# Moving the gate product and the low part of x for z from GpSimd to VectorE in a Mamba-2 block with a box-filter layer

## The chip, the cores and the metric

The program runs on all 8 NeuronCores of one Trainium2 chip. Each core takes one of 8 images of 64x64 pixels and 384 channels, and no core talks to another. The metric is the device time in microseconds (us) of the slowest core. TensorE, VectorE (DVE in the profile), ScalarE (ACT) and GpSimd (POOL) run each an instruction list of its own, SyncE (SP) issues the DMAs; all are ordered by semaphores alone.

## The reference, cut to what matters

For each image, `x` being 4096 tokens of 384 channels:

```
g  = group_norm(x)
z, xBC, dt = split(g @ W_in)                    # 768, 768 + 16 + 16, 12 columns
xBC = silu(depthwise_conv3x3(xBC) + b)          # B, C: 16 states; x: 12 heads of 64
y   = ssd(x * dt, -exp(A_log) * dt, B, C) + D * x
y   = layer_norm(y) * gamma + beta
x   = x + (y * silu(z)) @ W_out                 # layer 0
x   = x + num / den of box sums of group_norm(x) # layer 1
```

Two lines of this matter here. One is `y * silu(z)`, the gate, once for each of 32 blocks of 128 tokens. The other is `g @ W_in` in its z columns: the kernel multiplies in a rounded float type, and so splits `g` into a high part (the rounded value) and a low part (the rest), and sums three products.

## The kernel before, in words

**Stages.** Load and group norm; set-up (splits of the weights, softplus of dt, first tile's projections and convolution); the scan over 8 tiles of 8 image rows (512 tokens), each in 4 slots i = 0 to 3 of 128 tokens, so 32 slots s = 4t + i; a tail; a second group norm; layer 1, in 32 slots of its own.

**The order of work is written out by hand.** Each engine has a `slot` function that the scan calls 32 times, and it runs its list in that order, waiting wherever a semaphore asks. Slot s of the engines:

- TensorE transposes the conv output of slot s (L697 to L702), in odd slots does the last third of a z projection (`z_proj`, L567), sums the decays for three groups of heads (L724) with an x projection (`in_proj`, L528) between the second and third, then in even slots two thirds of a z projection and in odd slots the output projection (`out_proj`, L580) of the half tile before, then transposes the scaled C (L732) and the normed y of slot s - 1 (L589), and builds y in `y_sums`: the direct part (L670), the part of the state (L675), and the mixed part (L682), which waits for `mix`. The state's product (L762) closes the slot.
- VectorE adds output projections to the residual (`add_out`, L1158), works through the taps of the next tile's convolution (`conv`, L1130), shared out over the slots by the table `CONV_PARTS` in four parts each, makes `bc_m`, `bc_scaled` and `x_dt` from the transposes, multiplies the decays (`mix`, L1293), then waits for the state's product, masks it (`gained`, L1304), updates the state (L1308) and takes the layer norm's sums of `y_sums` (L1316 to L1324). In slot i = 2 a third of `CONV_PARTS` comes behind the state's update, and `x_low` (L1094), the low part of x for the x projection, ahead of it.
- ScalarE takes the exponentials of the decays, norms y of slot s - 1 (`y_norm`), copies the scaled C, spreads the state, in odd slots takes the high part of x for z (`xz_high`), then scales and shifts the transposed y (`y_scale`, into `y_affine`), and does silu of z and of the conv. `y_scale` of a slot waits until the gate has read the one before.
- GpSimd masks the sums for the decays (`mask_decays`, L436, two instructions for each group of heads, each released by a sum on TensorE that frees the buffer), takes the small power of the layer norm (`ln_root`, L408 and L410), in odd slots the low part of x for z (`xz_low`, L423, 128x768), and multiplies silu(z) by `y_affine` in place (`gate_rows`, L418, 128x768).

**Who waits for the two steps that the change touches.** `xz_lo` is read by TensorE in the z projections of the next even slot. The gate of slot s - 1 is computed in slot s; the output projection of slot s needs the gates up to slot s - 2, and `last_out(0)`, the first half of the last output projection, the gate of slot 30; `last_out(1)` needs that of slot 31.

**The tail.** Behind slot 31, VectorE does `add_out(7, 0, 1)`. Its count in `out_added` lets SyncE load the residual of the last half tile into `xres` (L367) and behind it the constants of the group norm (L373), and frees `proj[1]` for `last_out(1)` (L777). VectorE adds `last_out(0)` and `last_out(1)` to that residual (L1334), takes statistics, and the second group norm begins.

Of the kernel before, what the change touches and what calls it, by code (L numbers as in the profile page):

```python
# [27 lines left out]
F32 = mybir.dt.float32  # L28
F32R = mybir.dt.float32r
ALU = mybir.AluOpType  # L30
# [3 lines left out]
P = 128  # L34
# [10 lines left out]
TILES = H // ROWS  # L45
SUBS = TT // P
NSUB = TILES * SUBS
HALF = TT // 2
# [30 lines left out]
Z_PARTS = ZC // 2  # L79
# [12 lines left out]
START = 4  # L92
# [30 lines left out]
def build(nc, A):  # L123
    with ExitStack() as ctx:
# [34 lines left out]
        xb = sb("xb", P, KC, (H + 1) * W)  # L159
# [23 lines left out]
        gate = sb("gate", P, 2, ZC, HALF)  # L183
# [3 lines left out]
        xz_hi = sb("xz_hi", P, KC, HALF, dtype=F32R)  # L187
        xz_lo = sb("xz_lo", P, KC, HALF, dtype=F32R)
# [31 lines left out]
        y_affine = sb("y_affine", P, ZC, P)  # L220
# [54 lines left out]
        xz_hi_ready = sem("xz_hi_ready")  # L275
        xz_lo_ready = sem("xz_lo_ready")
# [19 lines left out]
        z_stored = sem("z_stored")  # L296
        out_projected = sem("out_projected")
        out_added = sem("out_added")
        x1_stats = sem("x1_stats")
        x_transposed = sem("x_transposed")  # L300
        x_transposed_read = sem("x_transposed_read")
# [18 lines left out]
        state_added = sem("state_added")  # L320
        y_stats = sem("y_stats")
        y_var = sem("y_var")
        y_rstd = sem("y_rstd")
# [61 lines left out]

        @block.gpsimd
        def _(e):
            for counted in (y_rstd, l1_out, rows_gated):
                e.sem_inc(counted, START)
            e.memset(conv_in[:], 0.0)  # L390
            e.memset(xb[:, :, H * W:(H + 1) * W], 0.0)
            e.memset(bc_in[:], 0.0)
            e.memset(state_diag[:], 0.0)
            e.memset(state[:], 0.0).then_inc(buffers_cleared, 1)
            e.memset(minus_half[:], -0.5).then_inc(minus_half_set, 1)
            e.memset(tiny[:], TINY).then_inc(tiny_set, 1)
            e.wait_ge(minus_half_set, 1)

            def root(n):

                e.wait_ge(gn_step, n * GN_STEPS + GN_STEPS)
                e.tensor_tensor(g_rstd[:], g_var[:], minus_half[:], ALU.pow).then_inc(gn_rstd, 1)

            def ln_root(sp):

                e.wait_ge(y_var, sp + 1)
                e.wait_ge(y_normed, START + sp)
                e.tensor_tensor(ln_rs[:, 0:1], ln_vm[:, 0:1], minus_half[:, 0:1], ALU.pow).then_inc(y_rstd, 1)  # L408
                e.wait_ge(y_rstd, START + sp * 2 + 1)
                e.tensor_tensor(ln_rs[:, 1:2], ln_vm[:, 1:2], ln_rs[:, 0:1], ALU.mult).then_inc(y_rstd, 1)  # L410

            def gate_rows(sp, t, i):

                h = i // 2
                e.wait_ge(y_scaled, START + sp + 1)
                e.wait_ge(z_stored, START + (t * 2 + h) * Z_PARTS + 3)
                v = gate[:, h, :, (i % 2) * P:(i % 2 + 1) * P]
                e.tensor_tensor(v, v, y_affine[:], ALU.mult).then_inc(rows_gated, 1)  # L418

            def xz_low(n):  # L420

                e.wait_ge(xz_hi_ready, n + 1)
                e.tensor_tensor(xz_lo[:], xb[:, :, n * HALF:(n + 1) * HALF], xz_hi[:].bitcast(F32),  # L423
                                ALU.subtract).then_inc(xz_lo_ready, 1)

            root(0)
            e.wait_ge(consts_loaded, 16 * len(CONSTS))
            e.tensor_tensor(d_diag[:], ident[:].unsqueeze(1).to_broadcast([P, ZC, P]),
                            d_chan[:].unsqueeze(2).to_broadcast([P, ZC, P]), ALU.mult).then_inc(d_diag_ready, 1)

            def mask_decays(n):

                e.wait_ge(decay_summed, START + n - 1)
                for part, src in enumerate((a_hi[:].bitcast(F32), a_lo[:])):
                    a = src[:, n * HG:(n + 1) * HG]
                    e.affine_select(a_tri[:, n % 2, part].rearrange("p (h l) -> p h l", h=HG),  # L436
                                    a.unsqueeze(2).to_broadcast([P, HG, P]), pattern=[[0, HG], [1, P]], base=0,
                                    channel_multiplier=-1, compare_op=ALU.is_ge, fill=0.0).then_inc(a_tri_ready, 1)


            added = 0
            for n, c in enumerate(FIRST_POOL):
                acc = conv_out[:, 0, c]
                e.wait_ge(conv_first_tap, c + 1)
                for tap in range(1, TAPS):
                    e.wait_ge(conv_first_tile_product, n * (TAPS - 1) + tap)
                    if added:
                        e.wait_ge(conv_first_tile_added, added)
                    e.tensor_tensor(acc, acc, x_dt[:, tap % 2, 0:TT], ALU.add).then_inc(conv_first_tile_added, 1)
                    added += 1  # L450
                if n == 0:
                    e.wait_ge(softplus_step, SP_STEPS)
                    for j in range(2):
                        mask_decays(j)

            def slot(t, u, i, first=False, top=False, left=0):
                s = t * SUBS + i
                mask_decays(s * NG + 2)
                if not first:
                    ln_root(s - 1)  # L460
                if s + 1 < NSUB:
                    for j in range(2):
                        mask_decays((s + 1) * NG + j)
                if i % 2 == 1 and s + 1 < NSUB:
                    xz_low((s + 1) // 2)
                if not first:
                    gate_rows(s - 1, t if i else t - 1, (i - 1) % SUBS)

            walk_scan(slot)
            ln_root(NSUB - 1)  # L470
            gate_rows(NSUB - 1, TILES - 1, SUBS - 1)
            root(1)

            def l1_add(q, t, i):

                total = num_den[q % L1_BUFFERS][:, 0]
                e.wait_ge(l1_reciprocal, q + 1)
                e.tensor_tensor(total, total, rec[:, i % 2], ALU.mult).then_inc(l1_terms, 1)
                e.wait_ge(out_stored[i], START + t * 16)
                e.wait_ge(l1_terms, q + 1)  # L480
                e.tensor_tensor(out_b[:, i], total, x1_t[q % L1_BUFFERS], ALU.add).then_inc(l1_out, 1)

            def l1_slot(t, u, i, stages=3, last=False):
                if stages > 2:
                    l1_add(t * SUBS + i - 2, t if i >= 2 else t - 1, (i - 2) % SUBS)

            walk_layer1(l1_slot)
            end = TILES
            for i in (SUBS - 2, SUBS - 1):
                l1_add((end - 1) * SUBS + i, end - 1, i)  # L490
# [593 lines left out]

        @block.vector
        def _(e):
            for counted in (l1_x_ready, state_added, x_transposed_read, out_added):
                e.sem_inc(counted, START)

            def x_low(tile):  # L1090
# [26 lines left out]
            def conv(t, u, pair, lo, hi, first=None):  # L1117


                first = 2 * pair if first is None else first  # L1120
                at = t * TPT + pair * TPP
                for n in range(lo, hi):
                    tap, c = n // 2 + 1, first + n % 2
                    if n < 2:
                        e.wait_ge(conv_first_tap, t * XC + c + 1)
                    else:
                        e.wait_ge(conv_tap, at + n - 1)
                    dy, dx = tap // 3, tap % 3
                    acc = conv_out[:, u, c].rearrange("p (r w) -> p r w", w=W)
                    e.scalar_tensor_tensor(out=acc, in0=conv_in[:, c, dy:ROWS + dy, dx:dx + W],  # L1130
                                           scalar=w_conv[:, c, tap:tap + 1], in1=acc,
                                           op0=ALU.mult, op1=ALU.add).then_inc(conv_tap, 1)

            def bc_conv(t):

# [115 lines left out]
            def slot(t, u, i, first=False, top=False, left=0):  # L1251
# [3 lines left out]
                def conv_part(n):  # L1255
                    if left:
                        for pair, lo, hi in CONV_PARTS[i][n]:
                            if pair == BCP:
                                bc_conv(t + 1)
                            else:  # L1260
                                conv(t + 1, 1 - u, pair, lo, hi)
# [36 lines left out]
                    x_low(t + 2)  # L1298
                if i != 2:
                    conv_part(3)  # L1300

                e.wait_ge(state_product, START + s + 1)
                e.wait_ge(state_added, START + s)
# [3 lines left out]
                for j in range(SJ):  # L1307
                    ins = e.scalar_tensor_tensor(out=state[:, j], in0=state[:, j], scalar=e_all[:, s, j:j + 1], in1=gained[:, j],  # L1308
                                                 op0=ALU.mult, op1=ALU.add)
                ins.then_inc(state_added, 1)  # L1310
                if i == 2:
                    conv_part(3)

# [11 lines left out]

            walk_scan(slot)
            end = TILES
            add_out(end - 1, 0, 1)

            e.wait_ge(residual_loaded[1], end * 16)  # L1330
# [107 lines left out]
```

## Time and profile before

| | |
|---|---|
| median of 3 runs | 915.1 us (914.72 to 996.83) |
| profiled execution | 915.67 us, slowest core's span 913.9 us |
| cores' spans in it | 910.7 to 913.9 us, mean granted TensorE clock 0.961 to 0.965 |
| load, group norm, set-up | 0 to about 145 us (with slot 0 of the scan) |
| rest of the scan | about 145 to 762 us |
| tail and second group norm | about 762 to 788 us |
| layer 1 | about 788 to 914 us |
| TensorE matmul busy | 812.8 us, 89% |
| VectorE busy | 735.5 us, 80% |
| ScalarE busy | 557.4 us, 61% |
| GpSimd busy | 387.8 us, 42% |

Times inside the kernel are counted from the span's start on core 0, the slowest. The profiled execution's own time is 1.8 us above its span (what lies round it) and 0.6 us above the median. A duration of one VectorE instruction contains a part that overlaps the next: in rows that merge several instructions, the merged time divided by their number is nearer to what one of them takes of the engine.

### The profile page before, as it was taken

How to read it: one execution, taken by the hardware profiler on the slowest of the kernel's cores; microseconds unless marked ns; L12 is line 12 of the kernel's file. 1: busy time of each engine (PE TensorE's matmuls, PEld its weight loads, DVE VectorE, ACT ScalarE, POOL GpSimd, SP SyncE). 2: the span in 40 equal slices, each digit the busy share in tenths (PEclk: the TensorE clock that was granted, in tenths of full speed). 3: DMA queues.
4: the chain of work that ended last, by engine and by line, in shares of the span. 5: the costliest groups of instructions: out<-in, count | busy, mean ns of one | idle time of the engine just before them, and what ended most of it. 6: DMA issues, size and time to landing. Idle time of an engine off the chain costs nothing.

```text
span 913.9 us, 15114 instructions; the slowest of 8 cores (910.7 to 913.9 us)
## 1 busy us (share of the span) xinstructions
PE 812.8 (89%) x5690; PEld 698.5 (76%) x5690; DVE 735.5 (80%) x1128; ACT 557.4 (61%) x1080; POOL 387.8 (42%) x397
## 2 busy tenths in 40 slices
PE   0394398999999999999999999999999898699996
PEld 0242286888888888888888888888878787599995
DVE  4689889979889898989888898989895431378996
ACT  0145547685766776576766766675755553188885
POOL 2119226345444444444453455344534521046655
PEclk9997599999999999999999999999999998699998
DMA  8600000000000000000000000000000000001111
GB/s 264 209 1 0 1 1 1 1 19 1 18 1 19 1 19 18 2 18 2 18 1 18 1 19 17 3 19 1 18 1 19 18 1 23 16 35 66 57 53 70
DMA packets 17911, 24.42 MB, mean 27 GB/s; under 512 B 2832, under 2 KB 14128, under 8 KB 17584
## 3 DMA queue, kind: packets, MB, share of 16 engines
q1 hardware_dynamic: 17840, 23.46, 8.3%
q8 instruction: 46, 0.75, 0.4%
q14 instruction: 25, 0.20, 0.1%
HBM read 17.16 MB, written 6.29 MB: 26 GB/s over the span
## 4 chain that ended last, share of the span: by engine, by line
PE 63%; DVE 25%; issue 3%; SPq 3%; ACT 3%; DMA 1%; POOL 1%; DVEq 0%; POOLq 0%; ACTq 0%
DVE conv_out L1130 12%; PE proj L580 10%; PE proj L528 8%; PE proj L567 8%; PE y_sums L682 7%; PE turned L803 5%; PE y_sums L670 3%; PE y_sums L675 3%; PE ring L724 3%; PE ring L813 3%; DVE bc_acc L1149 3%; PE y_sums L813 2%; PE turned L589 2%; PE turned L697 2%; SPq L360 2%
## 5 line engine op out<-in xcount | busy, mean ns | idle before, releaser
L1130 DVE SCALAR_TENSOR_TENSOR conv_out<-conv_in,w_conv,conv_out 128x512 f32<-128x512 f32 x368 | 324.6, 945 | 0.0
L436 POOL TENSOR_SCALAR_AFFINE_SELECT a_tri<-a_hi 128x512 fp32r<-128x512 f32 x96 | 77.0, 802 | 180.0 <-PE ring L724 180.0
L418 POOL TENSOR_TENSOR gate<-gate,y_affine 128x768 f32<-128x768 f32 x32 | 79.3, 2477 | 120.4 <-ACT y_affine L843 120.4
L580 PE MATMUL proj<-gate,w_out 128*128 128x256 f32 x540 | 127.2, 386 | 0.0
L580 PEld LDWEIGHTS proj<-gate,w_out 128*128 128x128 f32 x540 | 101.4, 192 | 13.5
L682 PEld LDWEIGHTS y_sums<-x_dt,mix 128*128 128x128 f32 x768 | 97.7, 191 | 14.2 <-DVE mix L1293 5.8
L682 PE MATMUL y_sums<-x_dt,mix 128*128 128x64 f32 x768 | 96.5, 269 | 2.1 <-DVE mix L1293 2.1
L843 ACT ACT_TABLE_LOAD x66 | 84.7, 1283 | 2.5 <-PEq L1430 1.3
L1304 DVE TENSOR_TENSOR gained<-ring,pair_mask 96x256 f32<-96x256 f32 x32 | 13.4, 418 | 88.5 <-PE ring L762 88.5
L843 ACT ACTIVATE gate<-proj 128x512 f32<-128x512 f32 x48 | 28.4, 592 | 86.2 <-PE proj L567 86.2
L436 POOL TENSOR_SCALAR_AFFINE_SELECT a_tri<-a_lo 128x512 fp32r<-128x512 f32 x96 | 81.0, 843 | 0.0
L843 ACT ACTIVATE mix<-ring 128x512 f32<-128x512 f32 x96 | 53.7, 592 | 32.6 <-PE ring L724 32.6
L843 ACT ACTIVATE y_affine<-turned,chan 128x128 f32<-128x128 f32 x192 | 70.2, 462 | 1.0 <-PE turned L589 1.0
L1293 DVE TENSOR_TENSOR mix<-mix,bc_m 128x512 f32<-128x512 f32 x96 | 66.1, 740 | 5.1 <-ACT mix L843 5.0
L724 PE MATMUL ring<-a_tri,after_r 128*128 128x512 f32 x192 | 59.4, 419 | 8.4 <-ACT mix L843 5.5
L423 POOL TENSOR_TENSOR xz_lo<-xb,xz_hi 128x768 fp32r<-128x768 f32 x15 | 33.2, 2210 | 79.0 <-ACT xz_hi L843 79.0
L843 ACT ACTIVATE cs<-ring 96x256 f32<-96x256 f32 x32 | 12.2, 381 | 71.4 <-PE ring L732 71.4
L567 PE MATMUL proj<-xz_hi,w_z_hi 128*128 128x256 f32 x288 | 54.1, 296 | 0.0
L803 PE MATMUL turned<-xres,conv_out 128*128 128x128 f32 x384 | 50.2, 282 | 0.4 <-ACT conv_out L843 0.4
L843 ACT ACTIVATE conv_out<-proj 128x384 f32<-128x384 f32 x86 | 36.3, 493 | 22.1 <-PE proj L794 22.1
L567 PE MATMUL proj<-xz_hi,w_z_lo 128*128 128x256 f32 x288 | 49.7, 280 | 0.0
L567 PE MATMUL proj<-xz_lo,w_z_hi 128*128 128x256 f32 x288 | 49.6, 280 | 0.0
(172 smaller groups left out, 1810.5 us busy)
## 6 DMA issues: line engine op xcount, KB each, us to landing
xb<-in_x SPq DMA_DIRECT2D x8, 768.0 KB, 13.3
xres<-in_x SPq DMA_DIRECT2D x16, 384.0 KB, 4.0
out<-gate SPq DMA_DIRECT2D x32, 192.0 KB, 1.9
gate<-in_w_xbc SPq DMA_DIRECT2D x1, 1152.0 KB, 11.2
w_out<-in_w_out SPq DMA_DIRECT2D x1, 1152.0 KB, 10.6
x_dt<-in_w_z SPq DMA_DIRECT2D x2, 384.0 KB, 6.4
y<-in_w_z SPq DMA_DIRECT2D x1, 384.0 KB, 7.8
xres<-in_band_c SPq DMA_DIRECT2D x1, 220.5 KB, 2.7
```

The costliest lines, as they stand in the source:

```text
L418: e.tensor_tensor(v, v, y_affine[:], ALU.mult).then_inc(rows_gated, 1)
L436: e.affine_select(a_tri[:, n % 2, part].rearrange("p (h l) -> p h l", h=HG), a.unsqueeze(2).to_broadcast([P, HG, P]), pattern=[[0, HG], [1 ...
L528: mm = e.matmul(proj[0][:], w[:, k, c * P:(c + 1) * P], x[:, k], start=(n == 0 and k == 0), stop=(n == len(parts) - 1 and k == KC - 1))
L567: mm = e.matmul(proj[1][:, c * HALF:(c + 1) * HALF], w[:, k, (2 * q + c) * P:(2 * q + c + 1) * P], x[:, k], start=(n == 0 and k == 0), sto ...
L580: mm = e.matmul(proj[1][:, n * HALF:(n + 1) * HALF], w_out[:, k, m * P:(m + 1) * P], gate[:, h, k], start=(k == 0), stop=(k == ZC - 1))
L682: return e.matmul(y_sums[:, h // (HEADS // 2), at:at + HD], mix[:, h // HG, (h % HG) * P:(h % HG + 1) * P], x_dt[:, i % 2, h * HD:(h + 1) ...
L724: mm = e.matmul(ring[j % 2], after_r[:], a_tri[:, (s * NG + j) % 2, part], start=(part == 0), stop=(part == 1))
L803: mm = e.matmul(turned[:, n, k * P:(k + 1) * P], src[:, i % 2, k * P:(k + 1) * P], band, start=True, stop=True)
L813: mm = e.matmul(l1_sums(i)[:, n, BAND_LO[k]:BAND_HI[k]], src[:, i % 2, k * P:(k + 1) * P], band_c[:, k, 0:BAND_HI[k] - BAND_LO[k]], start= ...
L843: return e.activation(out, in_, func, **kw)
L1130: e.scalar_tensor_tensor(out=acc, in0=conv_in[:, c, dy:ROWS + dy, dx:dx + W], scalar=w_conv[:, c, tap:tap + 1], in1=acc, op0=ALU.mult, op1 ...
L1293: e.tensor_tensor(v, v, bc_m[:].unsqueeze(1).to_broadcast([P, HG, P]), ALU.mult).then_inc(mix_ready, 1)
```

## The change

VectorE gets `gate_rows` and `xz_low` as functions of its own with unchanged operands, and GpSimd loses both. In VectorE's slot, `xz_low` stands in odd slots ahead of the wait for the state's product, and `gate_rows` behind the state's update and ahead of what is left of the slot (in i = 2 a part of the convolution, then the layer norm's sums). The last `gate_rows`, for slot 31, stands behind the scan and ahead of `add_out(end - 1, 0, 1)`.

```diff
@@ gpsimd
-            for counted in (y_rstd, l1_out, rows_gated):
+            for counted in (y_rstd, l1_out):
                 e.sem_inc(counted, START)
...
-            def gate_rows(sp, t, i):
-
-                h = i // 2
-                e.wait_ge(y_scaled, START + sp + 1)
-                e.wait_ge(z_stored, START + (t * 2 + h) * Z_PARTS + 3)
-                v = gate[:, h, :, (i % 2) * P:(i % 2 + 1) * P]
-                e.tensor_tensor(v, v, y_affine[:], ALU.mult).then_inc(rows_gated, 1)
-
-            def xz_low(n):
-
-                e.wait_ge(xz_hi_ready, n + 1)
-                e.tensor_tensor(xz_lo[:], xb[:, :, n * HALF:(n + 1) * HALF], xz_hi[:].bitcast(F32),
-                                ALU.subtract).then_inc(xz_lo_ready, 1)
...
                 if s + 1 < NSUB:
                     for j in range(2):
                         mask_decays((s + 1) * NG + j)
-                if i % 2 == 1 and s + 1 < NSUB:
-                    xz_low((s + 1) // 2)
-                if not first:
-                    gate_rows(s - 1, t if i else t - 1, (i - 1) % SUBS)
 
             walk_scan(slot)
             ln_root(NSUB - 1)
-            gate_rows(NSUB - 1, TILES - 1, SUBS - 1)
             root(1)
@@ vector
-            for counted in (l1_x_ready, state_added, x_transposed_read, out_added):
+            for counted in (l1_x_ready, state_added, x_transposed_read, out_added, rows_gated):
                 e.sem_inc(counted, START)
...
+            def gate_rows(sp, t, i):
+            # body as above
+            def xz_low(n):
+            # body as above
...
                 if i != 2:
                     conv_part(3)
+                if i % 2 == 1 and s + 1 < NSUB:
+                    xz_low((s + 1) // 2)
 
                 e.wait_ge(state_product, START + s + 1)
                 e.wait_ge(state_added, START + s)
...
                 ins.then_inc(state_added, 1)
+                if not first:
+                    gate_rows(s - 1, t if i else t - 1, (i - 1) % SUBS)
                 if i == 2:
                     conv_part(3)
...
             walk_scan(slot)
             end = TILES
+            gate_rows(NSUB - 1, end - 1, SUBS - 1)
             add_out(end - 1, 0, 1)
```

## Rows read from the trace of the kernel before

**Rows 1.** Busy time of two engines, share of the span, instructions.

```profile
PE 812.8 (89%) x5690; PEld 698.5 (76%) x5690; DVE 735.5 (80%) x1128; ACT 557.4 (61%) x1080; POOL 387.8 (42%) x397
```

**Rows 2.** Busy time by stretch: PE, PEld, DVE, ACT, POOL, clock, DMA.

```profile
145.00:170.00 25.00, 24.00 (x194) 19.49 (x193) 24.54 (x35) 18.48 (x37) 10.62 (x11) 0.93 0.01 2
170.00:665.00 495.00, 492.38 (x3415) 421.61 (x3414) 439.31 (x756) 334.53 (x647) 224.08 (x228) 1.00 0.04 11
665.00:775.00 110.00, 98.07 (x674) 85.66 (x675) 53.45 (x114) 56.02 (x110) 38.26 (x46) 0.96 0.05 13
```

**Rows 3.** Who waited for whom, 145 to 775: us in total, times, longest.

```profile
DVE gained L1304 <- PE ring L762: 85.0, 23, 7.9
...
PE ring L724 <- ACT mix L843: 5.5, 3, 1.8
...
PE y_sums L682 <- DVE mix L1293: 2.1, 6, 0.4
```

**Rows 4.** Groups by line, GpSimd, 145 to 775: count, busy, mean, idle before.

```profile
L418 POOL TENSOR_TENSOR gate<-gate,y_affine 128x768 f32<-128x768 f32 x32 | 79.3, 2477 | 120.4 <-ACT y_affine L843 120.4
...
L423 POOL TENSOR_TENSOR xz_lo<-xb,xz_hi 128x768 fp32r<-128x768 f32 x15 | 33.2, 2210 | 79.0 <-ACT xz_hi L843 79.0
```

**Rows 5.** Timeline of VectorE, set-up: start, us, instruction.

```profile
49.11 0.95 DVE L1187 TENSOR_TENSOR xz_lo<-xb,xz_hi 128x768 fp32r<-128x768 f32 x1
...
50.85 1.82 DVE L1190 TENSOR_TENSOR w_z_lo<-x_dt,w_z_hi 128x768 fp32r<-128x768 f32 x2
```

**Rows 6.** Timeline of VectorE, slot 18 (i = 2) and its neighbours.

```profile
487.24 5.20 DVE L1130 SCALAR_TENSOR_TENSOR conv_out<-conv_in,w_conv,conv_out 128x512 f32<-128x512 f32 x6
...
490.37 0.74 DVE L1130 SCALAR_TENSOR_TENSOR conv_out<-conv_in,w_conv,conv_out 128x512 f32<-128x512 f32 x1
...
494.17 4.97 DVE L1130 SCALAR_TENSOR_TENSOR conv_out<-conv_in,w_conv,conv_out 128x512 f32<-128x512 f32 x5
...
500.73 0.41 DVE L1304 TENSOR_TENSOR gained<-ring,pair_mask 96x256 f32<-96x256 f32 x1
```

**Rows 7.** Timeline of GpSimd, slot 18.

```profile
488.82 1.08 POOL L436 TENSOR_SCALAR_AFFINE_SELECT a_tri<-a_lo 128x512 fp32r<-128x512 f32 x1
495.20 2.06 POOL L418 TENSOR_TENSOR gate<-gate,y_affine 128x768 f32<-128x768 f32 x1 [5.30 <-ACT y_affine L843]
```

**Rows 8.** Timeline of TensorE, slots 18 and 19, idle time in brackets.

```profile
493.09 1.10 PE L682 MATMUL y_sums<-x_dt,mix 128*128 128x64 f32 x8 [0.35 <-DVE mix L1293]
...
498.04 0.64 PE L762 MATMUL ring<-x_dt,bc_scaled 128*32 128x128 f32 x12
...
510.73 0.38 PE L580 MATMUL proj<-gate,w_out 128*128 128x256 f32 x1
511.22 0.31 PE L732 MATMUL ring<-ident,bc_scaled 128*96 128x128 f32 x1
```

**Rows 9.** Timeline of TensorE, slot 2.

```profile
152.23 0.63 PE L724 MATMUL ring<-a_tri,after_r 128*128 128x512 f32 x1 [1.00 <-DVE gained L1304]
```

**Rows 10.** Timelines of TensorE, VectorE, GpSimd and SyncE's queue, the tail.

```profile
761.78 4.29 PE L777 MATMUL proj<-gate,w_out 128*128 128x128 f32 x36
...
771.43 6.97 PE L777 MATMUL proj<-gate,w_out 128*128 128x128 f32 x36 [4.17 <-POOL gate L418]
...
762.36 0.61 DVE L1308 SCALAR_TENSOR_TENSOR state<-state,e_all,gained 96x128 f32<-96x128 f32 x2
...
764.32 0.41 DVE L1158 TENSOR_TENSOR xb<-proj,xres 128x256 f32<-128x256 f32 x1
...
768.35 0.56 DVE L1334 TENSOR_TENSOR xb<-proj,xres 128x384 f32<-128x384 f32 x1 [3.15 <-DMA xres<-in_x]
...
769.58 1.80 POOL L418 TENSOR_TENSOR gate<-gate,y_affine 128x768 f32<-128x768 f32 x1 [4.27 <-ACT y_affine L843]
...
764.76 0.54 SPq L367 DMA_DIRECT2D xres<-in_x  x1
```

**Rows 11.** Busy time by stretch, as in Rows 2: the last output projection.

```profile
771.40:778.50 7.10, 6.97 (x36) 6.78 (x36) 0.06 (x1) 0.00 (x0) 0.00 (x0) 0.60 0.00 0
```

More of the change, by code:

```diff
@@ L1132, in conv @@
                                            op0=ALU.mult, op1=ALU.add).then_inc(conv_tap, 1)
+            def gate_rows(sp, t, i):
+                h = i // 2
+                e.wait_ge(y_scaled, START + sp + 1)
+                e.wait_ge(z_stored, START + (t * 2 + h) * Z_PARTS + 3)
+                v = gate[:, h, :, (i % 2) * P:(i % 2 + 1) * P]
+                e.tensor_tensor(v, v, y_affine[:], ALU.mult).then_inc(rows_gated, 1)
+            def xz_low(n):
+                e.wait_ge(xz_hi_ready, n + 1)
+                e.tensor_tensor(xz_lo[:], xb[:, :, n * HALF:(n + 1) * HALF], xz_hi[:].bitcast(F32),
+                                ALU.subtract).then_inc(xz_lo_ready, 1)
             def bc_conv(t):
```

## The prediction, made before the changed kernel was run

> **What bounds the kernel now.** Busy shares first: VectorE has 80%, TensorE 89%, so VectorE looks like the second narrowest engine, and it is about to get 47 more instructions [rows 1]. Then the stretches: from 170 to 665 us, the body of the scan, TensorE's matmuls cover 492.38 of 495 us while VectorE has 439.31 [rows 2]. TensorE's instruction list is the pace there, and only its 2.6 us of gaps can be gained. Then the waits: VectorE stood idle 85.0 us, 23 times, for the state's product, 3.7 us each; TensorE waited for VectorE's `mix` 2.1 us in 6 waits, one for each slot i = 2 of tiles 1 to 6 (slots 6 to 26), and 5.5 us for ScalarE [rows 3]. The latter lie in the last slots, behind a table load, with VectorE idle; the change leaves them alone. So the question in the scan is not how much VectorE work comes or goes, but what reaches TensorE's wait in i = 2.
>
> **What one moved instruction costs VectorE.** On GpSimd the gate takes 2.48 us and the low part 2.21 [rows 4]. VectorE did the same low part once in the set-up in 0.95 us, and two of its shape in 1.82 [rows 5]; so one overlaps the next by 0.08 and takes 0.87 of the engine. For 32 + 15 instructions that is 41 us. Bounds for the gate, which VectorE never did: 0.87, and, if a mask of GpSimd stands beside it, 0.39 more (next paragraph). I take 0.87: in slot 18 it would run from 483.5 to 484.4, and the first mask there came at 484.6.
>
> **What VectorE gets back.** A tap of the convolution alone takes 0.74 [rows 6], so five take 5 x 0.74 - 4 x 0.08 = 3.38. The five beside the gate of slot 18 took 4.97 [rows 6, 7]: 1.59 us lost to one GpSimd product. The six taps from 487.24 should take 4.04 and took 5.20; GpSimd masks ran beside the first of them until 489.90 [rows 6, 7], three masks for 1.16 us, 0.39 each. So a moved product that stood beside taps frees 1.59 and costs 0.87. The Trainium skill's page GPSIMD Engine Reference, section Key points, says that GpSimd shares its SBUF interfaces with VectorE and contends with instructions that have two SBUF inputs; this trace agrees, by the 1.59.
>
> **Part 1: the gate behind the state's update, slots i = 2.** In i = 1 VectorE is on time for the product, so the gate's 0.87 goes in full onto what follows: layer norm sums, `x_dt`, six taps, `mix`. TensorE reaches its wait 0.35 before `mix` is there [rows 8]. Relief: with the taps 0.87 later, one of the three masks is over before they start; 0.39 back. The stall grows by 0.87 - 0.39 = 0.48, in 6 slots **+2.9 us**. Bounds: no relief, +0.87 each, +5.2; all three masks clear, -0.29 each, -1.7. I take one mask, as GpSimd's start there is set by its own earlier masks and by the small power, which moves by 0.1 only.
>
> **Part 2: the rest of i = 2 and i = 3.** VectorE no longer shares with the gate on GpSimd (-1.59), so it comes to the product, for which it was 500.73 - 498.68 = 2.05 late [rows 6, 8], 1.1 earlier; then its own gate, +0.87: `x_dt` of i = 3 is ready 0.2 earlier than before, against a TensorE that is 0.48 later. The gap of 0.11 ahead of L732 [rows 8], in five tiles, goes: **-0.5 us** (bounds: 0 and -0.5).
>
> **Part 3: i = 0, i = 1, and the low part.** `xz_low` comes ahead of the wait for the product in odd slots, whose idle time [rows 3] holds 0.87. Were that cover gone, it would cost 0.87 in 15 slots, 13 us. Behind its wait for ScalarE's high part stands the state's update, but GpSimd got that high part 5 us ahead of VectorE's reaching the place. The gate's wait for `y_affine` has the same kind of cover: in slot 18 GpSimd started on it at 495.20 [rows 7], VectorE would at about 500.5. Readers: the z projection of the next slot comes 8 us later, the output projection reads gates a slot older. ScalarE's scaling waits for the gate before, also a slot old. The layer norm's numbers come 0.87 later, but GpSimd takes them up behind its masks, and ScalarE's norm stands behind the third exponential: covered by about 1 us, at 0. In i = 0 and i = 1 `x_dt` and `mix` are 2.6 us or more ahead of TensorE; 0.87 changes nothing. Cost: 0.
>
> **Part 4: start of the scan.** TensorE waits 1.00 us in slot 2 for `gained` of slot 1 [rows 9]. There both GpSimd products stand beside VectorE work. -1.59 twice, +0.87 for `xz_low`: `gained` comes up to 2.3 earlier, and the gap goes: **-1.0 us** (bounds 0 and -1.0). The granted clock averages 0.93 from 145 to 170 [rows 2], which is 25 x 0.07 / 0.5 = 3.5 us at 1.2 GHz instead of 2.4; if that stretch goes with the gap, another -1.7. I leave it out of the sum and in the range.
>
> **Part 5: the tail.** `last_out(0)` started at 761.78 with its gate long done, and took 4.29 [rows 10]. Now gate 30 follows the state's update, 762.97 [rows 10] + 0.87 = 763.8, so `last_out(0)` runs from 763.9 to 768.2, and the transposes of y behind it, before at 766.4, go 1.8 later. ScalarE's scaling, and so gate 31, moves from 769.58 to 771.4 [rows 10]. It takes 0.87 instead of 1.80, done at 772.3. But `add_out(7, 0, 1)`, at 764.32 before, now stands behind it [rows 10], and `last_out(1)` waits for its count: 0.41 more, 772.7 against 771.43: **+1.3 us**. The residual's DMA moves from 764.76 [rows 10] to 772.7; VectorE had it at 768.35, 3.6 after the issue, so now at 776.3, ahead of the end of `last_out(1)`, 779.7. Hidden, with 3.4 us to spare; the constants' DMAs behind it too. `last_out(1)` ran 6.97 us at a granted clock of 0.60, where `last_out(0)` took 4.29 [rows 10, 11]: a clock that stays up gives -2.7, one at half all through 2 x 4.29 - 6.97 = +1.6. Tail: -1.4 to +2.9.
>
> **Sum.** 2.9 - 0.5 - 1.0 + 1.3 = +2.7 us on the profiled 915.67, which is 918.4; the median lay 0.6 below that, so 917.8.
>
> **Rivals.**
> - **Slower, the block does not come back.** If the 1.59 is given back by waits elsewhere (the masks falling on other taps), i = 2 costs the full 0.87 and the next gate puts 0.87 more on `x_dt` of i = 3, which had no margin: 6 x 1.74 = +10.4, tail +2.9: 915.1 + 13.3, about 928. It decides from the point where the freed time in i = 2 is under 0.87 us. For it: VectorE is without idle time there. Against: 1.59 in every such slot.
> - **Faster, VectorE's gaps all close.** All masks clear in i = 2: its stalls vanish (-2.1), -0.5, -1.0, clock -1.7, tail 0: 915.1 - 5.3, about 910. For it: the 47 products on GpSimd do block. Against: the gate stands exactly on the path to `mix` of i = 2.
> - **VectorE paces the scan.** Then 47 x (1.59 - 0.87) = -33 us, about 882. TensorE's 2.6 us of gaps in 495 speak against it. The Trainium skill's GPSIMD Engine Reference, section Engine selection, gives elementwise work to VectorE because GpSimd is about twice as slow with two inputs; the trace agrees on the durations, 2.48 and 2.21 against 0.95, and by that rule alone one would expect this rival's gain.
> - **Every gate lands on the path.** 28 slots x 0.87 + 1.3 = +26, about 941. The idle 3.7 us in 23 slots speak against it. If stalls of 0.8 us also pulled the clock down, as the 1.00 in slot 2 may have, it would get near.
>
> **How the numbers follow.** Forecast case 0.65, with its own range 913 to 924; block not given back 0.12; gaps closed 0.15; VectorE paces 0.03; every gate on the path 0.05. The range 911 to 926 takes in the forecast's bounds, with one or two clock falls of 1.7 us each, and part of both small rivals; it leaves about 0.2 outside. The two outer rivals alone pass 2% (under 896.8 or over 933.4), about what a measurement can tell: faster 0.03, same 0.92, slower 0.05.
>
> **What would show it.** Taps of about 0.74 where GpSimd's products stood, none above 2 us; the L682 wait in i = 2 at about 0.8 instead of 0.35; no gap in slot 2; gates of 0.95 on VectorE; `last_out(0)` starting at 2 us behind the state's product, `last_out(1)` 1.3 later counted from there, and the residual landing before it ends. Wrong would make it: gate instructions over 1.3 us, a new TensorE wait in i = 0 or i = 1, a wait of VectorE for `y_affine`, or a changed clock in layer 1.

## The result: 0.25% faster, and the profile after

The changed kernel takes 912.81 us in the median of 10 runs, against 914.79 for the kernel before on the same chip; the ratio is 0.9975, with a 95% interval of 0.9965 to 0.9985. So it is 2.0 us faster, where 2.7 us slower was forecast. The profiled execution took 910.69 us, the quickest of the ten; eight lie between 911.9 and 913.3. Some medians here count executions in which the cores of one die ran at a lower clock (976.29 us is one of the ten); the ratios leave them out.

The head of the page of the kernel after, then its VectorE groups of the scan (busy and mean duration; idle time before):

```profile
span 908.8 us, 15114 instructions; the slowest of 8 cores (906.9 to 908.8 us)
...
PE 805.4 (89%) x5690; PEld 694.2 (76%) x5690; DVE 733.1 (81%) x1175; ACT 556.3 (61%) x1080; POOL 261.0 (29%) x350
```

```profile
L1111 DVE SCALAR_TENSOR_TENSOR conv_out<-conv_in,w_conv,conv_out 128x512 f32<-128x512 f32 x313 | 229.4, 796 | 0.0
...
L1121 DVE TENSOR_TENSOR gate<-gate,y_affine 128x768 f32<-128x768 f32 x32 | 30.3, 947 | 5.8 <-ACT y_affine L824 5.8
```

VectorE has 47 instructions more and is busy 2.4 us less than in [rows 1]. A gate of 0.95 us took the place of one of 2.48 on GpSimd [rows 4]. On core 0, 19 of VectorE's 368 taps took over 2 us before, and none does now. TensorE is busy 7.4 us less, for the same 5690 matmuls: its clock stood lower for less time, and that turned out to be where the result comes from.

**The slot the prediction was about.** VectorE in slot 18 of the kernel after, answering [rows 6]:

```profile
481.27 0.95 DVE L1121 TENSOR_TENSOR gate<-gate,y_affine 128x768 f32<-128x768 f32 x1
...
485.88 4.66 DVE L1111 SCALAR_TENSOR_TENSOR conv_out<-conv_in,w_conv,conv_out 128x512 f32<-128x512 f32 x6
...
492.27 3.39 DVE L1111 SCALAR_TENSOR_TENSOR conv_out<-conv_in,w_conv,conv_out 128x512 f32<-128x512 f32 x5
```

The gate costs what was forecast. The five taps that stood beside GpSimd's gate take 3.39 instead of 4.97. The six taps ahead of `mix` take 4.66 instead of 5.20: 0.54 came back, 0.39 was forecast. TensorE's total wait for `mix` in slots i = 2 is this row of the waits, 170 to 662 us, beside the 2.1 of [rows 3]:

```profile
PE y_sums L663 <- DVE mix L1288: 4.1, 6, 0.7
```

**Slot 27, which the change hardly touches.** TensorE, first in the kernel before, then after (idle time in brackets):

```profile
667.77 1.08 PE L724 MATMUL ring<-a_tri,after_r 128*128 128x512 f32 x4
670.68 0.73 PE L724 MATMUL ring<-a_tri,after_r 128*128 128x512 f32 x2 [1.83 <-ACT mix L843]
671.25 7.03 PE L580 MATMUL proj<-gate,w_out 128*128 128x256 f32 x24
```

```profile
668.92 0.73 PE L705 MATMUL ring<-a_tri,after_r 128*128 128x512 f32 x2 [1.82 <-ACT mix L824]
669.49 5.34 PE L561 MATMUL proj<-gate,w_out 128*128 128x256 f32 x24
```

Both stand idle the same 1.8 us, for the same reason. Behind it 24 matmuls take 7.03 us before and 5.34 after. A table of stretches has the reason; these rows are of core 1, before and then after (columns as in [rows 2], the granted clock third from the end):

```profile
662.00:676.00 14.00, 12.17 (x74) 10.10 (x73) 13.61 (x29) 6.36 (x10) 4.83 (x9) 0.88 0.01 2
```

```profile
660.00:674.00 14.00, 12.18 (x82) 10.34 (x81) 12.45 (x27) 6.35 (x10) 4.54 (x8) 1.00 0.00 1
```

A mean of 0.88 over 14 us is 3.4 us at 1.2 GHz instead of 2.4, and costs 1.7 us. In the profiled execution of before this fall is in slot 27 of all eight cores, in that of after on none.

**Where the 5.3 us between core 0's two spans (913.9 and 908.6 us) went**, from the ends of the last matmul of each slot (L762 before, L743 after), core by core. They are distances between rows in the traces of all eight cores. Figures are before -> after.

| stretch | before | after | cores' difference |
|---|---|---|---|
| slot 2 | 17.6 (18.2 where the clock fell) | 16.4 | -1.2 to -1.9 |
| slots i = 2, 6 of them | 97.3 | 99.4 | +2.1 |
| slots i = 3, 6 of them (to slot 23) | 144.5 to 144.8 | 142.9 | -1.5 to -1.8 |
| slot 27 | 23.4 | 21.7 | -1.7 |
| start of last_out(1) behind the product | 9.6 | 10.7 | +1.1 |
| duration of last_out(1) | 7.0 (6.5 on core 1) | 5.9 | -1.1 (-0.6) |
| from its end to layer 1's first matmul | 11.2 (10.5 on core 1) | 10.5 | -0.7 (0) |
| slots i = 0 and i = 1 of tiles 1 to 6, slots 28 to 31 | | | 0 (but for one core's fall before) |

The rest is layer 1, from 0.9 us shorter to 1.0 longer by core, and the set-up, which no step of the change touches and which differs by over 2 us between cores of one execution. The waits of the scan and the tail come to about +0.2 us in sum, the stretches in which only the clock differs (slot 27, last_out(1), the way to layer 1) to -3.5.

That is one execution of each kernel. Over all executions that the ratios count, the granted clock, averaged over the cores, is 0.963 for the kernel before (14 executions, beside the first four experiments) and 0.969 for the changed kernel (10), and the cores' spans average 911.1 and 908.4 us. So the clock differs between the two kernels in general, and not only in the two traces. It also tells the cores of the changed kernel apart: those at 0.966 ended at 910.4 us on average, those at 0.970 at 907.3.

### The profile page after: what moved, and what is told of

It is laid out like the page before. It is cut to its first block, busy times and chain, and to the rows that moved or that the text cites. A ratio compares the mean times of both kernels' runs of the same rounds, so it can differ in the third digit from the quotient of the medians.

```text
span 908.8 us, 15114 instructions; the slowest of 8 cores (906.9 to 908.8 us)
## 1 busy us (share of the span) xinstructions
PE 805.4 (89%) x5690; PEld 694.2 (76%) x5690; DVE 733.1 (81%) x1175; ACT 556.3 (61%) x1080; POOL 261.0 (29%) x350
## 4 chain that ended last, share of the span: by engine, by line
PE 69%; DVE 14%; issue 8%; SPq 3%; POOL 2%; ACT 1%; DMA 1%; DVEq 0%; POOLq 0%; ACTq 0%
PE proj L561 11%; PE proj L509 9%; PE proj L548 9%; PE y_sums L663 8%; DVE conv_out L1111 7%; PE turned L784 5%; PE ring L705 3%; PE y_sums L651 3%; PE y_sums L656 3%; PE ring L794 3%; PE y_sums L794 2%; PE turned L678 2%; POOL a_tri L422 2%; PE ring L743 2%; PE turned L570 2%
## 5 line engine op out<-in xcount | busy, mean ns | idle before, releaser
L1111 DVE SCALAR_TENSOR_TENSOR conv_out<-conv_in,w_conv,conv_out 128x512 f32<-128x512 f32 x368 | 284.7, 838 | 0.0
L422 POOL TENSOR_SCALAR_AFFINE_SELECT a_tri<-a_hi 128x512 fp32r<-128x512 f32 x96 | 65.8, 685 | 483.0 <-PE ring L705 483.0
L422 POOL TENSOR_SCALAR_AFFINE_SELECT a_tri<-a_lo 128x512 fp32r<-128x512 f32 x96 | 77.7, 809 | 0.0
L1288 DVE TENSOR_TENSOR mix<-mix,bc_m 128x512 f32<-128x512 f32 x96 | 63.8, 717 | 3.4 <-ACT mix L824 3.2
L509 PE MATMUL proj<-x_hi,w_xbc_hi 128*128 128x512 f32 x126 | 39.5, 423 | 10.5 <-ACT conv_in L824 10.5
L651 PEld LDWEIGHTS y_sums<-d_diag,conv_out 128*128 128x128 f32 x384 | 46.9, 191 | 1.9
```

Of the source, the lines that this page charges most:

```text
L509: mm = e.matmul(proj[0][:], w[:, k, c * P:(c + 1) * P], x[:, k], start=(n == 0 and k == 0), stop=(n == len(parts) - 1 and k == KC - 1))
L651: return e.matmul(y_sums[:, c // KC, (c % KC) * P:(c % KC + 1) * P], conv_out[:, u, c, tok], d_diag[:, c], start=(c % KC == 0), stop=False ...
L1288: e.tensor_tensor(v, v, bc_m[:].unsqueeze(1).to_broadcast([P, HG, P]), ALU.mult).then_inc(mix_ready, 1)
```

## The experiments

The theory from these stretches: the waits of the change cancel, and the measured gain is the granted clock, which falls or does not fall behind the same idle times of TensorE. The rivals: the gain belongs to one of the two moved steps by its waits; or the fall has nothing to do with idle time.

### One half of the change each

```diff
# e1, on the changed kernel: xz_low back in GpSimd's slot, taken out of VectorE's
+                if i % 2 == 1 and s + 1 < NSUB:
+                    xz_low((s + 1) // 2)
# e2, on the kernel before: xz_low taken out of GpSimd's slot, into VectorE's
                 if i != 2:
                     conv_part(3)
+                if i % 2 == 1 and s + 1 < NSUB:
+                    xz_low((s + 1) // 2)
```

> Only the gate is moved; the low part of x for z stays on GpSimd. Theory (the gate's block on VectorE in i = 2 is what came back, and the low part never stood beside work that matters after slot 1): slots i = 2 last 16.57 us and slots i = 3 23.82 us as in the changed kernel, slot 2 of the scan at most 0.4 us longer than there (16.4), time within 1 us of the changed kernel's, about 912.8. Rival (the low part carries part of the gain): slots i = 3 go back to 24.1 us and the time to about 914.5.

> Only the low part of x for z is moved; the gate stays on GpSimd. Theory: slots i = 2 stay at 16.23 us (gap 0.35 before the mixed part), slots i = 3 at 24.1, slot 2 of the scan loses about 0.7 of its 1.0 us gap; the fall of the granted clock in slot 27 stays (23.4 us); the tail is that of before. Time about 914. Rival (the low part carries the gain): time about 912.8 with slots i = 3 at 23.8.

Measured: gate alone 913.69 us (ratio 0.9983, 0.9972 to 0.9995), low part alone 911.17 (0.9958, 0.9942 to 0.9974). By slots both came out as the theory had it. Gate alone: i = 2 at 16.56, i = 3 at 23.82, slot 2 at 16.7. Low part alone: i = 2 at 16.22, i = 3 at 24.12, slot 2 at 16.85, tail as before. The gate alone is also within 1 us of the changed kernel, as expected. The time of the low part alone did not follow: it was forecast at 914 and is the fastest of three. Its waits account for 0.8 us of the 3.8. Its cores show where the rest can come from. TensorE in slot 27 of that one execution, cores 0 and 2:

```profile
667.33 0.73 PE L716 MATMUL ring<-a_tri,after_r 128*128 128x512 f32 x2 [1.83 <-ACT mix L835]
667.90 5.34 PE L572 MATMUL proj<-gate,w_out 128*128 128x256 f32 x24
```

```profile
666.87 0.73 PE L716 MATMUL ring<-a_tri,after_r 128*128 128x512 f32 x2 [1.83 <-ACT mix L835]
667.45 7.03 PE L572 MATMUL proj<-gate,w_out 128*128 128x256 f32 x24
```

Same program, same idle time, and the clock fell on one core and not on the other: on four of eight in this execution, on six with the gate alone. Those two with the gate alone that were spared ended at 908.0 and 907.6 us, the others at 908.6 to 911.9. Since the time is that of the slowest core, one fallen core is enough to set it.

### The gate's place

```diff
# e3, on the changed kernel, in VectorE's slot
+                if i == 1 and not first:
+                    gate_rows(s - 1, t if i else t - 1, (i - 1) % SUBS)
                 e.wait_ge(state_product, START + s + 1)
...
-                if not first:
+                if not (i == 1) and not first:
                     gate_rows(s - 1, t if i else t - 1, (i - 1) % SUBS)
# e4: the same with i != 2, and the last add_out ahead of the last gate_rows
```

> The changed kernel, but in slots i = 1 the gate stands ahead of the wait for the state's product, in idle time, instead of behind the state's update. Theory (the 0.87 us on the chain to mix of i = 2 is what the change costs): TensorE's gap before the mixed part in slots i = 2 goes from 0.69 back to 0.35 us, those slots from 16.57 to 16.23; six of them, -2.0 us, about 910.8. Rival (the gap grew because the masks moved, not by the gate's place): slots i = 2 stay at 16.5 or more, no gain.

> The changed kernel with the gate ahead of the wait for the state's product in slots i = 0, 1 and 3, and the last add_out ahead of the last gate. Theory: slots i = 2 at 16.23 us (-2.0 in sum); in the tail last_out(0) starts with the state's product instead of 2.05 us behind it, and last_out(1) 8.7 us behind it instead of 10.7 (-2.0). Together 909 us. Rival (the idle time of TensorE ahead of last_out(1) then lasts as long as in the kernel before, over 3.7 us, and the granted clock stays at half for 6.8 us as there): the tail gives back 1 us or more of it, about 910.5. Rival (VectorE waits for y_affine in the early place and holds up the state): gained starts late in i = 0 or 3, and the time is 912 or more.

Gate early in i = 1: 912.5 us (0.9977, 0.9966 to 0.9988). Slots i = 2 are back at 16.20, the wait for `mix` is 1.9 us in sum again. So the gate's place was the cost:

```profile
PE y_sums L663 <- DVE mix L1288: 1.9, 6, 0.3
```

But only 0.3 of the 2.0 us arrived in the median, and none in the ratio (0.9977 against 0.9975). Slot 27 is at 23.4 on all eight cores, slot 31 has a fall of its own on six. Both together: 911.98 us (0.9962, 0.9947 to 0.9976), 909 expected. `last_out(0)` starts with the product and `last_out(1)` 8.7 us behind it, as forecast; slot 27 fell on all cores, slot 31 on four. TensorE's last output projection on cores 0 and 1:

```profile
766.85 6.87 PE L758 MATMUL proj<-gate,w_out 128*128 128x128 f32 x36 [3.29 <-DVE gate L1121]
```

```profile
763.19 5.77 PE L758 MATMUL proj<-gate,w_out 128*128 128x128 f32 x36 [3.29 <-DVE gate L1121]
```

The first rival of that run held on half of the cores. Their spans are 909.2 and 903.7 us; 1.7 of that is a fall in slot 31, 1.1 this row, 1.9 the set-up. Apart from the falls, the slots of the four experiments have the lengths that the theory gives them, and their times do not follow from the waits alone. That asked for a test of the clock itself.

### The clock held up by matmuls that nobody reads

```diff
# e5 on the kernel before, e6 on the changed one; between the second and the third sum of decays
+                        if s >= NSUB - 5:
+                            e.wait_ge(bc_stored, START + TILES)
+                            for k in range(7 if i % 2 else 3):
+                                e.matmul(proj[0][:], w_xbc_hi[:, k % KC, 0:P], x_hi[:, k % KC], start=True, stop=True)
                         e.wait_ge(decay_exps_ready, s * NG + 1)
...
             y_transpose(NSUB - 1)
+            for k in range(12):
+                e.matmul(y_sums[:, 0], w_xbc_hi[:, k % KC, 0:P], x_hi[:, k % KC], start=True, stop=True)
             last_out(1)
```

> The kernel before with matmuls that nobody reads, put where TensorE stood idle: 3 ahead of its wait in slots 28 and 30, 7 in slots 27, 29 and 31, 12 between the last transposes of y and last_out(1). Theory (idle TensorE in these places pulls the granted clock down, and that, not the waits of the scan, made most of the difference between the two kernels): slot 27 lasts 21.7 us on all eight cores instead of 23.4, slots 28 to 31 74.25 on all, last_out(1) about 4.3 us instead of 7.0; time 915.0 - 1.7 - 2.7 = about 910.5, and with a quicker second group norm down to 909.5. Rival (the falls come at set times whatever TensorE does): slot 27 stays at 23.4, time 915.

> The changed kernel with the same unread matmuls. Theory: what is left of the difference to the filled kernel before is its waits alone: slot 2 -1.25 us, slots i = 2 +2.1, slots i = 3 -1.75, start of last_out(1) +1.1, in sum +0.2 us, so the same time as the filled kernel before within 1 us, about 910. Rival (the change gains by its waits, the clock is a bystander): 2 us below the filled kernel before, about 908.

Measured against the kernel before (915.37 beside them): 909.78 us for the filled kernel before (0.9944, 0.9930 to 0.9957), 910.46 for the filled changed kernel (0.9953, 0.9940 to 0.9966). Slot 27 takes 21.72 on all sixteen cores, slots 28 to 31 74.2. The rival, that the falls come whatever TensorE does, is out for these places. In the filled kernel before, TensorE in slot 27 and the tail:

```profile
667.67 1.80 PE L724 MATMUL proj<-x_hi,w_xbc_hi 128*128 128x512 f32 x7
...
670.23 5.34 PE L580 MATMUL proj<-gate,w_out 128*128 128x256 f32 x24
...
764.23 3.05 PE L788 MATMUL y_sums<-x_hi,w_xbc_hi 128*128 128x512 f32 x12
768.65 4.29 PE L781 MATMUL proj<-gate,w_out 128*128 128x128 f32 x36 [1.37 <-POOL gate L418]
```

24 matmuls in 5.34 instead of 7.03, 36 in 4.29 instead of 6.97 [rows 10], with work added and none taken away. And with the clock held in both, the change is no longer faster: 0.7 us slower by the medians, 0.2 expected from its waits, the two intervals overlapping. The clock now averages 0.971 in both kernels, and the cores' spans 906.2 and 906.5 us. Two cores of the filled changed kernel still had a fall, at 759 us behind the new 2.05 us of idle time ahead of `last_out(0)`, and theirs are the two longest spans (909.1 and 908.7, the others 904.6 to 907.7).

The same matmuls went into e2:

```diff
# e9, on e2, beside the 12 in the tail
+                        if s >= NSUB - 5:
...
+                            for k in range(7 if i % 2 else 3):
...
```

> Only the low part of x for z moved, with the unread matmuls of the filled kernels. Its place between the two filled kernels is what its waits give: slot 2 of the scan 0.75 us shorter than in the filled kernel before (17.6 to 16.85), all else as there. Theory (waits add up once the clock is held): 0.8 us below the filled kernel before, 909.8 - 0.8 = 909.0. Rival (moving the low part has a gain of its own that the unfilled run showed, 3.8 us): about 906.

Measured: 908.64 us (0.9924, 0.9887 to 0.9961), slot 2 at 16.85 on seven cores. This is 1.1 us below the filled kernel before, with 0.8 expected, so of the 3.8 us of the unfilled half about 3 were the clock, which averages 0.968 over its four counted executions. In its interval of 3.4 us either way this time alone would prove little, but it is where the slots put it.

### What one product of GpSimd costs

```diff
# e8, on the changed kernel, in GpSimd's slot behind the masks
+                if i == 2:
+                    e.wait_ge(y_scaled, START + s)
+                    e.tensor_tensor(spare[:], w_out[:, 0:2], w_out[:, 2:4], ALU.mult)
```

> The changed kernel with a product of 128x768 on GpSimd that nobody reads, in slots i = 2 where the gate stood in the kernel before. It measures the block by itself. Theory: the five taps beside it take 4.97 us again instead of 3.39; VectorE is 2.0 late for the state's product instead of 0.46, and x_dt of slots i = 3, 0.5 us ahead of TensorE in the changed kernel, is about 1.1 to 1.3 late: slots i = 3 of tiles 1 to 5 grow from 23.82 to about 25.0, 5 to 7 us in sum, time about 919. Rival (the block costs nothing on the path, slots i = 3 owe their 0.3 us to something else): slots i = 3 stay at 23.82.

Measured: 920.64 us (1.0062, 1.0045 to 1.0079). VectorE in slot 18:

```profile
494.61 4.97 DVE L1115 SCALAR_TENSOR_TENSOR conv_out<-conv_in,w_conv,conv_out 128x512 f32<-128x512 f32 x5
499.50 1.74 DVE L1079 TENSOR_TENSOR x_lo<-xb,x_hi 128x1536 fp32r<-128x1536 f32 x1
501.17 0.41 DVE L1305 TENSOR_TENSOR gained<-ring,pair_mask 96x256 f32<-96x256 f32 x1
```

and TensorE in slot 19:

```profile
506.31 0.70 PE L709 MATMUL ring<-a_tri,after_r 128*128 128x512 f32 x2 [0.40 <-POOL a_tri L423]
...
512.53 0.42 PE L717 MATMUL ring<-ident,bc_scaled 128*96 128x128 f32 x2 [0.33 <-DVE x_dt L1280]
```

The taps take 4.97 us, the very figure of [rows 6]. Six slots i = 3 grow from 142.9 to 150.0, 1.18 each; half of it is the wait for `x_dt` that was expected, the other half a wait for the masks of GpSimd, which was not. So an unread product in i = 2 costs 7 us in all. In the kernel before, the gate stood beside the same five taps and cost 0.3 for each slot i = 3. What differs here, as far as argued and not tested, is that VectorE does two gates of its own as well, 1.74 us ahead of that `x_dt`.

### A kernel that beats both

```diff
# e7, on the changed kernel with the unread matmuls of e5; the later call of gate_rows stays for i = 2
+                if i != 2 and not first:
+                    gate_rows(s - 1, t if i else t - 1, (i - 1) % SUBS)
...
-            gate_rows(NSUB - 1, end - 1, SUBS - 1)
             add_out(end - 1, 0, 1)
+            gate_rows(NSUB - 1, end - 1, SUBS - 1)
```

> The changed kernel with the gate early in slots i = 0, 1 and 3, add_out ahead of the last gate, and the same unread matmuls. Theory: waits against the filled changed kernel: i = 2 -2.0 us, slot 2 -0.35, start of last_out(1) -2.0: 4.3 us below it, about 906, and no fall of the clock in slots 27 to 31 on any core. Rival (falls appear elsewhere in place of those filled): the gain is under 2.5 us.

Measured: 905.33 us (0.9897, 0.9883 to 0.9912). No core has a fall in slots 27 to 31; slots i = 2 at 16.2, slot 2 at 16.0, `last_out(1)` 8.7 us behind the product. It is 5.1 us below the filled changed kernel, where 4.3 were expected; two cores of that one had a fall at 759 us, and none has here. The waits of e4 did not arrive in its own time and do here. Counted from the kernel before, the waits of the changed kernel, of the low part alone and of this one come to +0.2, -0.8 and -4.3 us (here slot 2 -1.6, slots i = 3 -1.8, start of last_out(1) -0.9). With the clock held, the three medians differ from the filled kernel before by +0.7, -1.1 and -4.5; without, they differed from the kernel before by -2.0, -3.8 and -3.0.

```diff
# e10, on e7: 12 more behind last_out(1), 3 between the sums of the second group norm, 9 ahead of layer 1
+            for k in range(12):
+                e.matmul(ring[0], w_xbc_hi[:, k % KC, 0:P], x_hi[:, k % KC], start=True, stop=True)
```

> The fastest kernel so far (gate early, add_out first, unread matmuls) with more of them in the second group norm: 12 behind last_out(1), 3 between its sums, 9 ahead of layer 1. Theory (the 13.7 us at half clock there come from TensorE's idle time and slow the first slots of layer 1): no fall of the clock from 760 us on but for the last few us, norm and first slots of layer 1 shorter by 1 to 3 us, about 903.5. Rival (the norm and the start of layer 1 go by VectorE and ScalarE, whatever the clock): within 0.5 us of 905.3.

Measured: 903.96 us (0.9861, 0.9806 to 0.9915). The norm and the start of layer 1, e7 and then this kernel:

```profile
775.00:800.00 25.00, 20.77 (x149) 19.94 (x150) 10.54 (x10) 12.99 (x29) 4.84 (x5) 0.77 0.03 12
```

```profile
775.00:800.00 25.00, 22.56 (x182) 20.86 (x182) 11.97 (x16) 14.67 (x33) 6.20 (x7) 1.00 0.05 16
```

From the end of last_out(1) to layer 1's first matmul it is 9.8 to 10.7 us by core instead of 10.5 to 11.0, and from there to the end 121.6 to 122.1 instead of 123.8 to 124.3. The core shown has no fall there; six of the eight have one of 3.4 us between 771 and 775, so the idle time is not wholly filled. In time the two intervals overlap (e7's is 0.9883 to 0.9912): the gain of 1.4 us is shown by the stretches and not by the times.

## Why the prediction was wrong

The sign was wrong: +2.7 us forecast, -2.0 measured, inside the stated range of 911 to 926 and against its direction.

- **The step that failed is the clock, left at its level of before in the sum.** Part 4 put -1.7 us for a fall "in the range" and not in the sum, and part 5 did the same with the clock of `last_out(1)`. The falls behind ScalarE's waits in the last slots were not seen: the prediction priced these waits at their 5.5 us alone [rows 3], though [rows 2] had a mean of 0.96 for 665 to 775 us, of which only part was the tail. Each fall was taken as a fixed cost of the kernel. The runs show that falls differ from kernel to kernel and from core to core: slot 27 fell on 8 of 8 cores before, on 0 after, and on 6, 4, 8, 8 and 4 in e1 to e4 and e8, behind the same 1.8 us of idle time, and costs 1.7 us where it falls; `last_out(1)` took 1.1 us less. What decides whether a core falls stays open, so no run shows that the two moved steps as such bring the better clock; they show that the gain goes when the clock is held.
- **How much of the miss that is.** From +2.7 to -2.0 it is 4.7 us. The waits came out at +0.2 instead of +2.7, mostly by parts 1 and 2; the other 2.2 us, and with them the sign, are the clock.
- **Part 1, right in kind, too dear by a third.** +0.34 in each of six slots, not +0.48: two thirds of the six taps' loss to masks would have been 0.77, one third 0.39; it was 0.54. Sum +2.1 instead of +2.9. e3 shows that the gate's place is the cause.
- **Part 2, too small.** The gap ahead of L732 was priced by the idle time shown, 0.11, at -0.5. By starts the wait is larger. TensorE in slot 19 of the kernel before, whose next row is the 511.22 of [rows 8], and then after:

```profile
505.77 5.34 PE L580 MATMUL proj<-gate,w_out 128*128 128x256 f32 x24
```

```profile
503.89 5.34 PE L561 MATMUL proj<-gate,w_out 128*128 128x256 f32 x24
509.07 0.38 PE L713 MATMUL ring<-ident,bc_scaled 128*96 128x128 f32 x2
```

  From the one start to the next it is 5.45 us before and 5.18 after, 0.27 instead of 0.11, and the slots are 0.3 shorter: -1.5 to -1.8 in sum. The ends of matmuls are modelled, and the idle time was under-read by it.
- **Part 3, right.** Slots i = 0 and i = 1 are unchanged to 0.02 us. `xz_low` hides in odd slots.
- **Part 4.** -1.2 without the clock, -1.0 forecast. With the gap the fall at 152 us went too, which three of the eight cores had. It was worth far less than the 1.7 us set for it: slot 2 takes 18.2 us with it and 17.6 without, but slot 3 then takes 23.8 and not 24.1, so 0.3 is left.
- **Part 5, mechanism and sizes right, but for the clock.** `last_out(0)` 2.05 us behind the product (2.0), `last_out(1)` +1.12 (+1.3), the residual's DMA issued after `add_out`. These are the rows of the kernel after:

```profile
760.36 4.29 PE L758 MATMUL proj<-gate,w_out 128*128 128x128 f32 x36 [2.04 <-DVE gate L1121]
...
769.01 5.88 PE L758 MATMUL proj<-gate,w_out 128*128 128x128 f32 x36 [3.71 <-DVE xb L1153]
...
768.89 0.54 SPq L367 DMA_DIRECT2D xres<-in_x  x1
...
772.72 0.56 DVE L1334 TENSOR_TENSOR xb<-proj,xres 128x384 f32<-128x384 f32 x1 [3.39 <-DMA xres<-in_x]
```

  The residual landed 2.2 us ahead of the end of `last_out(1)`, 3.4 forecast.
- **The rivals.** The block did come back: e8 gives its price. "VectorE paces" and "every gate on the path" are excluded by slots i = 0 and i = 1. The first also counted 1.59 us for all 47 products, where the trace of before has 19 long taps on core 0; what came back is about 41 + 2.4 = 43 us, 0.9 for each product. "Gaps all close" came nearest in time, for a reason that it named only in part: the gap of i = 2 did not close, it doubled.

With the waits as measured and the clock as before, the sum would have been +0.2. What a profile of one execution could have told is that, and that 5 to 6 us of this kernel hang on the clock behind a handful of idle times; e5 shows that amount.

## What to carry to other kernels

Where TensorE paces a kernel, list its idle times with the granted clock behind each before any sum of waits is made: a short idle time can cost nearly as much behind it as in it (1.7 us behind 1.83 in slot 27), and whether it does may differ between cores of one execution. A gain or loss of a few us is then settled by comparing slot lengths core by core, or by holding the clock with work that nobody reads on both sides; without that the times did not come in the order of the waits (911.17, 911.98 and 912.50 us for waits of -0.8, -4.3 and -2.3, in e2, e4 and e3). When work moves to a busy engine, put it ahead of a wait that is idle anyway (e3: six slots shorter by 2.2 us in sum), and in a tail behind whatever frees a buffer or issues a transfer.

## What the hardware showed that was not expected

- TensorE's clock fell to 1.2 GHz behind idle times of 1.0 us (slot 2, two or three of eight cores), 1.83 us (slots 27 and 31) and 2.05 us (ahead of `last_out(0)` in e1, e3, e6 and e8, on one or two cores), in stretches where TensorE was otherwise busy, and each time for 3.4 us. That costs 1.7 us in slots 27 and 31, 1.4 to 1.5 at `last_out(0)`, and 0.3 in slots 2 and 3 together. Behind 0.98 us in slots 28 and 30, and behind the same 1.83 us in slot 29, it fell on no core of any trace. The Trainium skill, page TensorE: Matmul & The Clock Gate, section What's actually happening, says that the slow clock is the default state and that activity releases it; e5 and e6 agree, by 5.34 instead of 7.03 us for 24 matmuls once the idle time was filled. Why the same idle time fells one core and not its neighbour was not tried; the traces show only that it does.
- Adding unread matmuls to the kernel before made it 0.56% faster (0.9944).
- One GpSimd product of 128x768 with two SBUF inputs took 1.58 us from VectorE's five taps, in the kernel before and in e8 alike (4.97 against 3.39), and a mask with one input about 0.39, a third of the 1.16 us that three of them cost. But it can go the other way. In slot 16 of the kernel before, ten taps took 0.67 us each, the last five of them beside a gate, and that gate took 4.57 us instead of about 2:

```profile
450.60 6.70 DVE L1130 SCALAR_TENSOR_TENSOR conv_out<-conv_in,w_conv,conv_out 128x512 f32<-128x512 f32 x10
...
454.42 4.57 POOL L418 TENSOR_TENSOR gate<-gate,y_affine 128x768 f32<-128x768 f32 x1 [6.08 <-ACT y_affine L843]
```
